# Expert loop of a two-layer transformer kernel: block owners kept in eight registers and loaded in mid-pass

### What is the reference?

```python
def body(acc, xs):                       # x + attention, selective ffn, grouped attention come before
    wg, wu, wd, p = xs                   # p: the token's normalized weight for this expert, 0 if not in its top 4
    g = jnp.clip(flat @ wg.T, -7.0, 7.0)
    u = jnp.clip(flat @ wu.T, -7.0, 7.0)
    return (acc + p[:, None] * (silu(g) * u @ wd.T), None)
out, _ = jax.lax.scan(body, jnp.zeros_like(flat), (gate_w, up_w, down_w, probs.T))
x = x + out + clamped_swiglu(flat, shared_gate_w, shared_up_w, shared_down_w)
```

### Which lines change?

The eight numbers were loaded at the start of each pass into fresh registers, and once more after the loop. Now eight registers are allocated once. They keep their numbers across the end of a pass, and are loaded again after the second `start_step` of the unrolled first steps and of each pass, between `gate_up` and `down`. Each use takes a copy of its register with `snap`. The separate load after the loop is gone. `eb_i` is four entries longer, and one VectorE instruction sets these to zero.

```diff
--- before.py
+++ after.py
@@ -340,7 +340,7 @@
         cnt = [cut(wd_all, i * EXPERTS, EXPERTS) for i in range(6)]
         cnti = [cut(bpb, i * EXPERTS, EXPERTS).bitcast(I32) for i in range(2)]
         slot = cut(bpb, 2 * EXPERTS, TILES * TOPK).bitcast(U32).rearrange("p (t k) -> p t k", t=TILES)
-        eb_i = sb("eb_i", [1, BLOCKS], I32)
+        eb_i = sb("eb_i", [1, BLOCKS + 4], I32)
         start_i = sb("start_i", [1, BLOCKS], I32)
 
         trips_i = sb("trips_i", [1, 2], I32)
@@ -1482,10 +1482,14 @@
                     ins = pe.transpose(bank[p][:, k * P:(k + 1) * P], xb[:, q, k * P:(k + 1) * P], ident[:, :])
                 ins.then_inc(xb_turned, 1)
 
-            def experts_of(first):
-                return nc.values_load_multi_w_load_instructions(
-                    eb_i[0:1, bass.ds(first, 8)], engines=[mybir.EngineType.PE], min_val=0, max_val=EXPERTS - 1,
-                    skip_runtime_bounds_check_because="the vector engine clamps every entry to the last expert")[1]
+            owner = [pe.alloc_register(f"owner{n}") for n in range(8)]
+
+            def load_owners(first):
+                pe.reg_load(owner, eb_i[0:1, bass.ds(first, 8)])
+
+            def expert(n):
+
+                return pe.snap(owner[n], min_val=0, max_val=EXPERTS - 1)
 
             def gate_up(b, e, p):
                 pe.wait_ge(xbT_copied, b + 1)
@@ -1504,43 +1508,50 @@
                 pe.matmul(bank[6 + p][:, 0:D], hidT[:, p, :], experts[:, bass.ds(e * EW + 2 * KD * INNER, D)],
                           start=True, stop=True).then_inc(y_ready, 1)
 
-            def finish_step(s, e, n, p, first=8):
+            def finish_step(s, n, p, first=8):
                 if first >= 3:
-                    down(s - 3, e[n - 3], 1 - p)
+                    down(s - 3, expert(n - 3), 1 - p)
                 if first >= 2:
                     turn_hidden(s - 2, p)
 
-            def start_step(s, i, e, n, q, first=8):
+            def start_step(s, i, n, q, first=8):
                 turn_block(i, q)
                 if first >= 1:
-                    gate_up(s - 1, e[n - 1], 1 - q % 2)
+                    gate_up(s - 1, expert(n - 1), 1 - q % 2)
 
             def four_blocks(i, more):
 
-                e = experts_of(4 * i - 4)
-                finish_step(4 * i, e, 4, 0)
-                for j in range(1, 4):
-                    start_step(4 * i + j, i, e, 4 + j, j)
-                    finish_step(4 * i + j, e, 4 + j, j % 2)
+                finish_step(4 * i, 5, 0)
+                start_step(4 * i + 1, i, 6, 1)
+                finish_step(4 * i + 1, 6, 1)
+                start_step(4 * i + 2, i, 7, 2)
+                load_owners(4 * i - 1)
+                finish_step(4 * i + 2, 3, 0)
+                start_step(4 * i + 3, i, 4, 3)
+                finish_step(4 * i + 3, 4, 1)
                 if more:
-                    start_step(4 * i + 4, i + 1, e, 8, 0)
-
-            e = experts_of(0)
-            for s in range(8):
-                start_step(s, s // 4, e, s, s % 4, s)
-                finish_step(s, e, s, s % 2, s)
-            start_step(8, 2, e, 8, 0)
+                    start_step(4 * i + 4, i + 1, 5, 0)
+
+            load_owners(0)
+            for s in range(6):
+                start_step(s, s // 4, s, s % 4, s)
+                finish_step(s, s, s % 2, s)
+            start_step(6, 1, 6, 2)
+            load_owners(3)
+            finish_step(6, 3, 0)
+            start_step(7, 1, 4, 3)
+            finish_step(7, 4, 1)
+            start_step(8, 2, 5, 0)
             trips = block_trips(pe)
             with pe.Fori(2, trips - 1) as i:
                 four_blocks(i, True)
             four_blocks(trips - 1, False)
             end = trips * 4
-            e = experts_of(end - 8)
-            gate_up(end - 1, e[7], 1)
-            finish_step(end, e, 8, 0)
+            gate_up(end - 1, expert(4), 1)
+            finish_step(end, 5, 0)
             turn_hidden(end - 1, 1)
-            down(end - 2, e[6], 0)
-            down(end - 1, e[7], 1)
+            down(end - 2, expert(3), 0)
+            down(end - 1, expert(4), 1)
 
             pe.wait_ge(gu_clipped, end)
             for k in range(TOPK - 1, -1, -1):
@@ -1772,7 +1783,8 @@
                 dve.wait_ge(spread_ready, 1)
                 starts, owners, froms, ends = (bank[6][:, i * P:i * P + BLOCKS] for i in range(4))
                 dve.tensor_copy(start_i[:, :], starts[0:1, :])
-                dve.tensor_copy(eb_i[:, :], owners[0:1, :])
+                dve.tensor_copy(eb_i[:, 0:BLOCKS], owners[0:1, :])
+                dve.tensor_scalar(eb_i[:, BLOCKS:], iota32[0:1, 0:4], 0.0, None, ALU.mult)
                 dve.tensor_scalar(tagb, owners, TAG, None, ALU.mult)
                 then(dve.tensor_scalar(valid, froms, iota_p[:, 0:1], None, ALU.is_le))
                 then(dve.scalar_tensor_tensor(out=valid, in0=ends, scalar=iota_p[:, 0:1], in1=valid,
```

### Where does the old version spend its time?

The page is one execution under the profiler, slowest core; times in us unless marked ns, Lnnn a source line. Parts: engine busy times, 40 slices in busy tenths (PEclk is TensorE's granted clock), DMA queues, the critical chain, the costliest instruction groups (busy, mean ns, idle before and its releaser), DMA issues.

```text
span 723.8 us, 14381 instructions
## 1 busy us (share of the span) xinstructions
PE 580.9 (80%) x4162; PEld 408.2 (56%) x4163; DVE 466.6 (64%) x1351; ACT 348.6 (48%) x902; POOL 242.6 (34%) x318
## 2 busy tenths in 40 slices
PE   4996669899887689788876688677458999989975
PEld 2654436465477644566554556354246778777854
DVE  4557548687058983757684653645758777777854
ACT  2541437576746456166643444542004556555660
POOL 1532001000511024255445144147622555545530
PEclk9997689999999799999989787777859999999988
DMA  7789976500000007695024034016233445444496
GB/s 225 192 246 245 217 151 196 162 2 2 3 1 1 1 26 220 192 211 207 3 71 160 23 114 146 16 60 255 82 110 93 136 147 160 136 136 137 153 374 250
DMA packets 49534, 95.20 MB, mean 132 GB/s; under 512 B 8580, under 2 KB 40524, under 8 KB 46924
## 3 DMA queue, kind: packets, MB, share of 16 engines
q1 hardware_dynamic: 41804, 75.34, 36.1%
q0 software_dynamic: 7680, 19.21, 7.1%
HBM read 58.54 MB, written 35.59 MB: 130 GB/s over the span
## 4 chain that ended last, share of the span: by engine, by line
PE 44%; DVE 23%; DMA 9%; issue 8%; ACT 6%; another core or an unknown queue 4%; POOL 4%; SPq 1%; DVEq 0%; POOLq 0%; ACTq 0%
PE banks L1493 6%; PE banks L1287 5%; DMA arena<-negT 5%; PE banks L1120 4%; PE banks L1243 4%; PE banks L1308 3%; PE banks L1504 3%; DVE mx L1800 3%; DVE mx L1803 2%; POOL results_by_rank L848 2%; PE banks L1126 2%; DMA arena<-results_by_rank 2%; PE banks L1188 2%; PE banks L1402 2%
## 5 line engine op out<-in xcount | busy, mean ns | idle before, releaser
L992 ACT ACTIVATE arena<-banks 128x512 f32<-128x512 f32 (+1 forms) x256 | 130.6, 547 | 123.5 <-PE banks L1287 73.3
L1287 PE MATMUL banks<-arena 98*128 98x256 bf16 (+1 forms) x512 | 93.2, 278 | 44.6 <-DMA arena<-negT 17.9
L848 POOL DMA_INDIRECT results_by_rank<-attn_w,goes x80 | 77.1, 964 | 90.6 <-issue 41.0
L1800 DVE TENSOR_REDUCE mx<-banks 128x4 f32<-128x1024 f32 x64 | 76.1, 1221 | 33.0 <-PE banks L1243 33.0
L1243 PE MATMUL banks<-arena 96*128 96x256 bf16 (+1 forms) x512 | 90.4, 283 | 5.6 <-DVE mx L1800 3.8
L1287 PEld LDWEIGHTS banks<-arena 98*128 98x128 bf16 x512 | 45.2, 104 | 81.0 <-DMA arena<-negT 19.6
L1803 DVE TENSOR_REDUCE mx<-banks 128x4 f32<-128x1024 f32 (+1 forms) x48 | 58.0, 1223 | 44.1 <-PE banks L1247 26.1
L1493 PE MATMUL banks<-arena,attn_w 128*128 x320 | 84.8, 388 | 0.5 <-issue 0.3
L810 POOL DMA_INDIRECT rows_by_expert<-arena,bpb x64 | 63.7, 995 | 29.5 <-issue 18.0
L1243 PEld LDWEIGHTS banks<-arena 96*128 96x128 bf16 x512 | 53.4, 106 | 23.9 <-DVE mx L1800 7.3
L1493 PEld LDWEIGHTS banks<-arena,attn_w 128*128 128x128 f32 x320 | 55.7, 194 | 5.9 <-issue 1.4
(11 more groups left out here) (237 smaller groups left out, 1133.1 us busy)
## 6 DMA issues: line engine op xcount, KB each, us to landing
arena<-parts_dram SPq DMA_DIRECT2D x72, 256.0 KB, 7.0
pvs<-rows_by_expert SPq DMA_DIRECT2D x80, 130.0 KB
parts_dram<-arena SPq DMA_DIRECT2D x24, 384.0 KB, 3.4
arena<-results_by_rank SPq DMA_DIRECT2D x6, 1024.0 KB, 9.7
arena<-in SPq DMA_DIRECT2D x2, 2304.0 KB
rows_by_expert<-zero SPq DMA_DIRECT2D x1, 4160.0 KB, 23.1
arena<-in SPq DMA_DIRECT2D x2, 1920.0 KB
arena<-in SPq DMA_DIRECT2D x3, 768.0 KB
```

Of the source, the lines that this page charges most:

```text
L848: pool.indirect_dma_start(ys, bass.IndirectOffsetOnAxis(ap=goes[:, j:j + 1], axis=0), yb[j], None).then_inc(y_stored[j], 16)
L992: act.activation(p_ring[n][:, i % P_RING, :], st_bank[RING_AT[n]["s", b, s] % 3][:, 0:P_WIDTH[n]], ACT.Exp, scale=HD ** -0.5).then_inc(exp ...
L1287: ins = pe.matmul(dst[:, at:at + SEQ - q0], keys, q_rows(n, slice(0, ROWS), s, b, q0, SEQ - q0), start=True, stop=(n == 0 or b < POOL_MASKS))
L1800: ins = dve.tensor_reduce(out, src.rearrange("p (q h k) -> p q h k", q=QT, k=nk), AX.X, ALU.max)
```

### How fast was the old version?

| | |
|---|---|
| time before, median of 3 | 723.19 us (721.07 to 727.6) |
| profiled execution, own time | 725.53 us |
| its span | 723.8 us |
| granted TensorE clock, mean | 0.898 |
| TensorE matmul busy | 580.9 us (80%) |
| VectorE, ScalarE, GpSimd busy | 466.6, 348.6, 242.6 us |
| `down` matmuls (L1504) | 160, two for each block: 80 blocks, 20 passes |
| TensorE's expert loop with its first and last steps | 563.5 to about 692 us |

### What was predicted before the run?

The prediction took TensorE to bound the expert loop and counted on winning 0.2 of the 0.52 us at each pass's start, about 0.2 x 18 = 3.6 us. It forecast 719.5 us, range 713.0 to 726.0.

### Faster or slower?

The kernel now needs 2.7% more time.

The kernel became slower: 744.6 us, median of 10 runs (741.34 to 748.04), against 725.13 us for the kernel before in the same comparison. The ratio is 1.027, with a 95% interval of 1.0236 to 1.0303. The profiled execution's span is 743.8 us.

What follows compares the result with a forecast made beforehand.

Steps and rivals of the forecast that it cites:

- What bounds the loop: In the expert loop TensorE is the bound: 1.62 us between two `down` products inside a pass, filled with matmuls.
- The load does not vanish, and it stands before the same `down` as ever: Load of eight numbers, moved to another step in mid-pass: the larger part of the 0.52 us, much of it staying visible.
- Parting the loop's end from the load: At a pass's start: two short stops may show less than one long; 0.2 of 0.52 us won, about 3.6 us.
- The way to the other side: Load in mid-pass stops TensorE for 0.5 us, the pass's start keeps its stop: 0.4 us more each pass, about 731 us.

### Why was the prediction wrong?

The main cause: the change let the load of the eight owners (the numbers of the experts that own the next blocks) begin at word 4i - 1 of the list, where it had begun at word 4i - 4. Counted from the list's first word, the first is never a multiple of 16 bytes (an uneven address), the second always is (an even one). From the uneven address TensorE's register load takes 2.25 us instead of 0.59, and `down`, which needs the first of the numbers, waits for it with TensorE standing still for 1.61 us in each pass. With the list stored one word later, so that the load in mid-pass begins at a multiple of 16, it took 0.75 us and the ratio of the kernel's time to that of the kernel before fell from 1.027 to 1.0058. With nothing but the address moved off in the kernel before, its loads took 2.16 us and the ratio was 1.0377.

- **What bounds the loop: right.** TensorE is the bound; a plain step of 1.62 us kept its length, and a stop of TensorE ahead of `down` went through to the end: the loop grew by 22.3 us and the profiled span by 20.0.
- **"The load does not vanish, and it stands before the same `down` as ever": this step failed.** The prediction let the load keep its length and asked only how much of it could be seen, at most the 0.52 us that the start of a pass cost. The diff changes the load's address from 4i - 4 to 4i - 1, and this was passed over. The load's own duration, 592 ns in the trace of the kernel before, has no place in the prediction's sum either, so a longer load had no price there.
- **Parting the loop's end from the load: no gain.** The prediction counted on 0.2 us for each pass, as two short stops may show less than one long one. The step that begins a pass did fall, from 2.03 to 1.81 us. But with the list stored one word later, so that the load in mid-pass was quick, the pass took 7.07 us against 7.00 before: the load's step, 1.91 us where a plain one takes 1.62, took back what the first step gave. The kernel was then slower by 0.2 to 1.0%; some 1.3 us of this come from its first load, which that edit made uneven. That only the step that begins a pass is longer than a plain one, as the prediction says, is not so either: the step behind it took 1.72 us in the kernel before.
- **The way to the other side: the right place, the wrong size.** The prediction named a stop of 0.5 us in mid-pass beside a stop left at the start, and 731 us. Both came: the step that begins a pass stayed 0.2 us too long (that the other engines' loops are the reason, as the prediction has it, no run shows). But the step with the load became 1.77 us too long (3.39 less 1.62), because the load had become nearly four times as long. The time, 744.6 us, lies outside the range, which ended at 726.0.
- **What softened it.** 18 passes, each 1.55 us longer, would have cost 28 us; 22.3 were measured in the loop. The kernel before lost some 5 us between 626 and 663 us to other stops, of which the slower loop has none; that the longer pass removed them is likely but not shown.

The Trainium skill, in "Runtime: NRT & Kernel Launch", section "Instruction fetch mechanics", puts a register load at about 200 ns for each register, even in bulk; it speaks of registers loaded from HBM, and the list here lies in SBUF. Here neither address gives 200 ns: the uneven one takes 281 for each (2246 for eight), the even one 74 (592 for eight), and the measurement decides.

"DMA: Bandwidth & Descriptors" of the Trainium skill, section "Latency and other measured facts", gives a floor of about 600 ns for such a load. The 592 ns of eight words agree with it; the load of one word took 419 ns in the kernel before, below it, and the measurement decides.

What stays open: the quick loads in mid-pass took 0.75 us in the median against 0.59 at the start of a pass, and three of them, at the same place and into the same registers, took 0.59 as well; no run shows why. Nor does one show why the step that begins a pass stays 0.2 us long without a load, or why seven words from word 0 took 1.26 us where eight took 0.78.

### What carries over to other kernels?

When a change moves a load of several numbers into registers, look at the address it begins at: keep it at a multiple of 16 bytes from where the quick loads began, by storing the list with an offset if need be, and measure the load again when the number of words changes. Before pricing such a move, read the load's own duration by its tile; register loads don't count as busy, and show in the timeline only as a stop with "issue" as its releaser. Here a load about as long as the work already issued ahead of it held TensorE up for 0.2 to 0.3 us in a pass, and moving it won nothing.

### What was not expected of the hardware?

A load of eight words into TensorE's registers took 0.59 to 0.78 us from a multiple of 16 bytes, counted from the list's first word, and in the median 2.16 to 2.25 us from 4, 8 or 12 bytes behind one (word 4i - 3, 4i + 2 and 4i - 1). From the uneven address the time grows with the words: 1.87 us for seven, 2.25 us for eight. From word 0, the one load of seven words took 1.26 us where eight took 0.78.
